# Two attention layers of a graph network: softmax parts moved earlier in the step order, masks stored from ACT's queue, one small stage merged, one normalisation rewritten

## The chip, the cores and the metric

The kernel runs on one core of one Trainium2 chip. The metric is the device time of one execution in microseconds (us). It is given as the median of the runs; durations inside the kernel come from one profiled execution.

A core has five engines that work side by side and wait for each other through semaphores: PE (matrix products), DVE (elementwise work and reductions), ACT (activations, here also the row by row scaling), POOL (here mostly the issue of indirect gathers) and SP (here only the issue of transfers). A transfer that an engine issues stands in that engine's queue, so what comes after it there waits until it is issued.

## The reference

The program is two layers of a graph network on 6250 nodes and 100,000 edges sorted by destination. Layer 0 has two graph convolutions, a linear attention mixer and a mixture of experts. Layer 1, which the change touches, has two graph attention convolutions (the first with 4 heads, the second with 1), a batch norm between them, a second mixer and a second mixture of experts. The part that matters is the attention convolution and its batch norm:

```python
def gat_conv(x, src, dst, W, a_src, a_dst, b, concat):
    n = x.shape[0]
    H, C = a_src.shape
    h = (x @ W).reshape(n, H, C)
    es = jnp.einsum('nhc,hc->nh', h, a_src)[src]
    ed = jnp.einsum('nhc,hc->nh', h, a_dst)[dst]
    e = jax.nn.leaky_relu(es + ed, negative_slope=0.2)
    m = jax.ops.segment_max(e, dst, num_segments=n)
    p = jnp.exp(e - m[dst])
    z = jax.ops.segment_sum(p, dst, num_segments=n)
    alpha = p / z[dst]
    out = jax.ops.segment_sum(h[src] * alpha[:, :, None], dst, num_segments=n)
...
h = gat_conv(x, src, dst, W0, a_src0, a_dst0, b0, concat=True)
h = batchnorm(h, gamma0, beta0)
h = jax.nn.elu(h)
h = gat_conv(h, src, dst, W1, a_src1, a_dst1, b1, concat=False)
```

## The kernel before

The program is a row of stages, each a block with one instruction stream per engine; a block ends when all of its streams have ended. Four stages matter here: `stage_mix1_tops` (column maxima for the mixer), `stage_gat` with 4 heads ("the first attention loop"), `stage_bn_project` (normalises the sums, takes batch statistics, projects), and `stage_gat` with 1 head ("the second attention loop"). An attention stage has a preparation and a loop.

**The loop.** The edges stand in 832 steps of 128 edges that go to one block of 128 nodes; 16 steps are a chunk, so there are 52 chunks. For each step POOL gathers 128 rows (L2154) into one of 64 slots, where it waits for the product of the step 60 to 64 before (`multiplied`, once in 4 steps). ACT scales the row by its softmax weight, one instruction for each head (L2246). PE multiplies it with a one-hot matrix (L2214) into one of four PSUM banks (`BANKS`), which it may fill again when DVE has added the old content. DVE adds the bank to the node sums in `acc` (L2076); each add also waits for the one before it, since both may go to the same node block. DVE also makes the one-hot matrices, 8 at a time (`make_hot`, L2053).

**The running softmax of a chunk** must be complete before ACT scales the chunk's first row. It goes back and forth between the engines: PE turns the scores of the gathered rows (`turn_es`, L2168), DVE takes maxima within steps (`local_maxima`, L2000 to L2008), PE turns four columns (`turn_strip`, L2174), DVE scans across the steps (`across_steps`, L2016 to L2032), ACT takes an exponential of how much a running maximum grew (`keep`, L2225), PE turns two columns back (`turn_columns`, L2180), DVE subtracts the maxima (`shift_scores`, L2037 to L2049), ACT exponentiates (L2229), PE turns the result (`turn_p`, L2187) and ACT puts it beside the rows (`place`, L2233). At a chunk's start the sums of the node block must be scaled down by how much the maximum grew: PE spreads the factor over the partitions (`spread_loss`, L2193, into `x_loss`) and DVE multiplies (`correct`, L2060). All turned pieces and `x_loss` lie in one PSUM bank, `x`. Because of that `turn_es` waits until the last correction is done (`corrected`), and `spread_loss` waits for `placed`.

**What sets the order.** Each engine's stream is written out: during chunk c the parts for chunk c + 1 stand at fixed steps j. A fifth strand, `side`, puts one block of the mixer's work at each chunk's end on all engines (`Mix1Context` in the first loop, `Mix1Output` in the second).

**The preparation.** SP loads the step records' destinations (`loaded`). DVE derives three masks, 7 groups of 128 steps. SP stores the masks into `record` in 21 transfers (L2122), and behind them in its queue stores the 7 pieces that DVE makes (L2125) and brings the node values for the next ones (L2116, two buffers). DVE may start on piece g only when its node values are there and everything of piece g - 2 has landed (`rec_out`). When all has landed, ACT zeroes `acc` (L2237, whose memory holds the masks) and the loop can start. POOL waits for `loaded`, issues 7 small gathers (`carry`, L2149) and then starts on the rows.

**The normalisation.** In `stage_bn_project` POOL multiplies each block's own rows by a share (L2770), DVE adds the sums times a reciprocal in four instructions per block, one for each head (L2715), PE turns the block and DVE takes statistics of the turned chunk two before (L2701).

## Time and profile before

| what | value |
|---|---|
| median of 3 runs | 6883.64 us (6882.8 to 6887.04) |
| time of the profiled execution | 6877.34 us |
| its span, first to last instruction | 6875.6 us |
| PE, DVE, POOL, ACT busy | 67%, 59%, 52%, 33% of the span |
| first attention loop, first to last add of DVE | 3479.4 to 4659.9 us |
| second attention loop, first to last add of DVE | 4902.7 to 6010.7 us |

The profiled execution lies 6.3 us below the median, and 1.7 us of it lie outside the span. The busy shares are means over stages with different limits, so they say nothing on a single stage. In a timeline row the columns are start, duration, engine (a q behind it means its instruction queue), line, operation, output from inputs, how many instructions were merged, and in brackets the idle time of the engine just before, with what ended it. In a table of waits the columns are who waited for whom, the total in us, how many times, and the longest wait.

### The profile page before, as it was taken

The numbers are of one execution on the slowest core, as the hardware profiler recorded it, in microseconds if no ns is written. First come the engines' busy times: TensorE is split into PE (matmuls) and PEld (weight loads), VectorE is DVE, ScalarE is ACT, GpSimd is POOL, SyncE is SP. The second block draws the span as 40 slices with busy tenths as digits, with TensorE's granted clock in tenths as the row PEclk, the third lists the DMA queues.
The fourth block names the chain that finished last, engine by engine and source line by source line (L and its number), as shares of the span: only waits on it lengthen the run. The fifth ranks groups of instructions, "written<-read, shape, count | busy, mean of one in ns | idle before, by whom it ended". The sixth has DMA issues, their size and how long they took to land. (4 is left out here: it accounts for less than half of the span.)

```text
span 6875.6 us, 84993 instructions
## 1 busy us (share of the span) xinstructions
PE 4580.9 (67%) x16998; PEld 3135.5 (46%) x16999; DVE 4026.9 (59%) x12711; ACT 2235.2 (33%) x7857; POOL 3551.1 (52%) x3658
## 2 busy tenths in 40 slices
PE   7467777665556576995456666665366666676599
PEld 7344555444444464663234444443244444433366
DVE  8755566555555564334377777777577777763010
ACT  0023333210000012221167777775344444432122
POOL 0177777637777732221566666644677767401222
PEclk9778888877777787997778888877677778787799
DMA  4143333323333332333644444422544444231321
GB/s 164 31 124 111 110 111 111 93 88 104 104 104 104 104 101 86 76 76 100 164 124 112 110 111 110 112 74 78 116 129 126 126 121 122 75 102 37 107 34 24
DMA packets 406887, 689.76 MB, mean 100 GB/s; under 512 B 88167, under 2 KB 286931, under 8 KB 405056
## 3 DMA queue, kind: packets, MB, share of 16 engines
q0 software_dynamic: 183760, 466.73, 25.8%
q1 hardware_dynamic: 222832, 219.92, 10.5%
q8 instruction: 85, 1.39, 0.1%
q14 instruction: 210, 1.72, 0.1%
HBM read 558.32 MB, written 116.41 MB: 98 GB/s over the span
## 5 line engine op out<-in xcount | busy, mean ns | idle before, releaser
L2154 POOL DMA_INDIRECT gat_rows<-table,src_idx x1664 | 1590.4, 956 | 702.2 <-issue 451.8
L438 POOL DMA_INDIRECT conv_rows<-table,tile_src x1568 | 1499.8, 957 | 687.5 <-issue 467.9
L472 PE MATMUL conv_part<-conv_rows,conv_hot 128*128 x3328 | 1091.8, 497 | 690.9 <-POOLq L431 620.9
L2214 PE MATMUL gat_bank<-gat_rows,gat_hot 128*128 128x264 f32 (+1 forms) x3328 | 1244.3, 517 | 224.3 <-ACT gat_rows L2246 205.5
L472 PEld LDWEIGHTS conv_part<-conv_rows,conv_hot 128*128 128x128 f32 x3328 | 822.2, 256 | 970.2 <-issue 813.6
L509 DVE TENSOR_TENSOR acc<-acc,conv_part 128x256 f32 x1664 | 701.4, 422 | 842.2 <-PE conv_part L472 717.7
L2246 ACT ACTIVATE gat_rows<-gat_rows 128x64 f32<-128x64 f32 (+1 forms) x4160 | 1155.1, 366 | 0.2
L2076 DVE TENSOR_TENSOR acc<-acc,gat_bank 128x264 f32 (+1 forms) x1664 | 703.1, 423 | 465.1 <-PE gat_bank L2214 330.3
L2214 PEld LDWEIGHTS gat_bank<-gat_rows,gat_hot 128*128 128x128 f32 x3328 | 729.8, 245 | 512.5 <-ACT gat_rows L2246 391.5
L496 DVE TENSOR_SCALAR conv_hot<-iota,lane,weight 128x128 f32<-128x128 f32 x1664 | 449.0, 360 | 5.7 <-PEq L91 5.7
L1365 ACT ACTIVATE mid_xt<-mid_pt 128x512 f32<-128x512 f32 x49 | 29.1, 595 | 1095.0 <-PE mid_pt L1202 1094.9
L2053 DVE TENSOR_SCALAR gat_hot<-iota,lane 128x128 f32<-128x128 f32 x1664 | 355.7, 303 | 0.3 <-DVE acc L1985 0.2
L789 ACT ACTIVATE mix_sq<-mix_kv 128x64 f32<-128x64 f32 x800 | 164.4, 270 | 561.2 <-PE mix_kv L752 561.2
L2168 PE MATMUL gat_x<-ident,gat_rows 128*64 128x128 f32 (+1 forms) x104 | 35.8, 344 | 429.5 <-DVE acc L2060 319.2
L1606 POOL DMA_INDIRECT x<-experts_y,experts_ids x64 | 100.3, 1568 | 394.2 <-DVE experts_y L1721 384.5
L3140 POOL DMA_INDIRECT out<-experts_y,experts_ids x56 | 86.3, 1542 | 380.6 <-ACT experts_y L3212 380.6
L2225 ACT ACTIVATE gat_kept_share<-gat_grown 1x4 f32<-1x4 f32 (+1 forms) x102 | 20.7, 203 | 747.9 <-DVE gat_grown L2032 747.9
L2168 PEld LDWEIGHTS gat_x<-ident,gat_rows 128*64 128x64 f32 (+1 forms) x104 | 12.2, 118 | 473.0 <-issue 361.8
L1642 PE MATMUL experts_py<-experts_w,xn 128*128 128x256 f32 x1024 | 222.3, 379 | 0.0
L1632 PE MATMUL experts_ph<-experts_xt,experts_w 128*128 128x512 f32 x512 | 221.7, 594 | 0.0
L3185 PE MATMUL experts_py<-experts_wd,experts_ht 128*128 x896 | 205.3, 393 | 10.1 <-issue 10.1
L224 PE MATMUL prep_psC<-prep_blk_hot,prep_lane_hot 128*128 128x98 f32 x1564 | 187.6, 279 | 29.6 <-DVE prep_blk_hot L289 29.6
(535 smaller groups left out, 6637.0 us busy)
## 6 DMA issues: line engine op xcount, KB each, us to landing
gat_rows<-table,src_idx POOLq DMA_INDIRECT x1664, 2.8
conv_rows<-table,tile_src POOLq DMA_INDIRECT x1568, 2.8
experts_w<-in_L_ffn_w SPq DMA_DIRECT2D x16, 1024.0 KB, 11.2
table<-acc SPq DMA_DIRECT2D x14, 896.0 KB, 4.9
gat_rec<-record SPq DMA_DIRECT2D x52, 160.2 KB
experts_x<-slots SPq DMA_DIRECT2D x8, 1032.0 KB, 5.9
slots<-zeros SPq DMA_DIRECT2D x8, 1024.0 KB, 14.7
experts_wd<-in_L_ffn_Wd POOLq DMA_DIRECT2D x8, 1024.0 KB
```

The source lines that it names most:

```text
L438: nc.gpsimd.indirect_dma_start(out=rows[:, t % RINGT, :], out_offset=None, in_=table, in_offset=bass.IndirectOffsetOnAxis(ap=k.tile_src[:, ...
L472: nc.tensor.matmul(part[j % BANKS][:, 0:D], hot[:, h, j, :], rows[:, bass.ds(slots[j], 1), :].rearrange("p a d -> p (a d)"), start=True, s ...
L496: last = nc.vector.tensor_scalar(hot[:, h, j, :], k.iota[:, :], k.lane[:, bass.ds(s + j, 1)], weights[:, bass.ds(s + j, 1)], ALU.is_equal, ...
L509: nc.vector.tensor_tensor(a, a, part[j % BANKS][:, 0:D].unsqueeze(1), ALU.add).then_inc(added, 1)
L1632: last = nc.tensor.matmul(ph[f % 4][:, 0:HW], w1_sb[:, h, c, f * P:(f + 1) * P], xt[:, c, half * HW:(half + 1) * HW], start=(c == 0), stop ...
L1642: last = nc.tensor.matmul(py[t % 2][:, 0:D], ht[:, f, t * P:(t + 1) * P], w2_sb[:, h, f, :], start=(f == 0), stop=(f == FC - 1))
L2053: last = nc.vector.tensor_scalar(hot[:, n % 2, j, :], k.iota[:, :], k.lane[:, G * n + j:G * n + j + 1], None, ALU.is_equal)
L2076: nc.vector.tensor_tensor(to, to, bank[j % BANKS][:, 0:ROW].unsqueeze(1), ALU.add).then_inc(added, 1)
L2154: nc.gpsimd.indirect_dma_start(out=rows[:, s % SLOTS, :], out_offset=None, in_=table, in_offset=bass.IndirectOffsetOnAxis(ap=k.src_idx[:, ...
L2214: nc.tensor.matmul(bank[s % BANKS][:, 0:ROW], hot[:, s // G % 2, s % G, :], rows[:, s % SLOTS, :], start=True, stop=True).then_inc(multipl ...
L2246: nc.scalar.activation(row[:, h, 0:W - 2], row[:, h, 0:W - 2], ACT.Copy, scale=row[:, h, W - 2:W - 1]).then_inc(scaled, 1)
L3185: last = nc.tensor.matmul(py[(t + h) % 2][:, 0:D], ht[:, f, t * P:(t + 1) * P], wd_sb[:, bass.ds(experts[t], 1), f * D:(f + 1) * D].rearra ...
```

## The change

It has five parts.

1. In the loops the softmax parts of chunk c stand at a step number relative to the chunk's first step, 16c, on all three engines (`due`). `turn_es` and `local_maxima` move from 14 and 15 steps ahead to 18, `across_steps` from 10 to 15, `shift_scores` from 7 to 12, ACT's exponential from 4 to 9 and `place` from 1 to 5. Those of chunk 1 run ahead of the loop.
2. `x_loss` moves from the shared bank `x` to unused columns of bank 0. `turn_es` no longer waits for `corrected`, `spread_loss` no longer waits for `placed` but stands behind the wait for its bank, and `correct` waits for the first product of the chunk.
3. The 21 mask stores go from SP's queue to ACT's, which is idle there. POOL gathers 4 rows before it waits for `loaded`.
4. `stage_mix1_tops` is no stage of its own any more; its instructions run at the head of the first attention stage.
5. In the normalisation each block takes one product over 256 columns in place and one addition, instead of four fused instructions over 64 columns.

```diff
-        x_loss = x[:, 3 * P + 2:3 * P + 2 + H]
+        x_loss = bank[0][:, 3 * P:3 * P + H]
...
+        def due(s, offset):
+
+            c, rest = divmod(s - offset, CHUNK)
+            return c if rest == 0 and 1 <= c < NC else None
...
                 def correct(c, blk):
-                    dve.wait_ge(loss_spread, c)
+                    dve.wait_ge(multiplied, CHUNK * c + 1)
                     dve.wait_ge(added, CHUNK * c)
...
+                def softmax(s):
+                    for offset, part in ((-18, local_maxima), (-15, across_steps), (-12, shift_scores)):
+                        c = due(s, offset)
+                        if c is not None:
+                            part(c)
+                for s in range(-CHUNK, 0):
+                    softmax(s)
+                for n in range(GROUPS):
+                    add_parts(n, lambda j: softmax(G * n + j))
...
-                sp.wait_ge(masked, 1)
-                for g in range(SG):
-                    for at, m, w in ((2 * P, reset, P + 1), (3 * P + 1, first_mask, P), (4 * P + 1, last_mask, P)):
-                        sp.dma_start(pieces[g, :, :, at:at + w], m[:, g, :].unsqueeze(1).to_broadcast([P, H, w])).then_inc(rec_out[g], 16)
...
                 for s in range(G * GROUPS):
+                    if s == EARLY_ROWS:
+                        pool.wait_ge(loaded, 16)
+                        for g in range(SG):
+                            nc.gpsimd.indirect_dma_start(out=carry[:, g, :], out_offset=None, in_=pair_table,
+                                                         in_offset=bass.IndirectOffsetOnAxis(ap=dst_i[:, g, 1:2], axis=0)).then_inc(carried, 16)
...
                     if c:
                         pe.wait_ge(placed, c)
-                    if c > 1:
-                        pe.wait_ge(corrected, c - 1)
...
                     pe.wait_ge(loss_done, c)
-                    pe.wait_ge(placed, c + 1)
-                    nc.tensor.matmul(x_loss, hot[0:1, 0, 0, :], loss[:, c % 2, :], start=True, stop=True).then_inc(loss_spread, 1)
+                    nc.tensor.matmul(x_loss, hot[0:1, 0, 0, :], loss[:, c % 2, :], start=True, stop=True)
...
+                    for offset, turn in ((-18, turn_es), (-13, turn_strip), (-10, turn_columns), (-7, turn_p)):
...
+                side.act_first(act)
+                act.wait_ge(masked, 1)
+                for g in range(SG):
+                    for at, m, w in ((2 * P, reset, P + 1), (3 * P + 1, first_mask, P), (4 * P + 1, last_mask, P)):
+                        act.dma_start(pieces[g, :, :, at:at + w], m[:, g, :].unsqueeze(1).to_broadcast([P, H, w])).then_inc(rec_out[g], 16)
...
+                    for offset, part in ((-11, keep), (-9, exponentiate), (-5, place)):
...
+                        each = rz[:, b, :].unsqueeze(2).to_broadcast([P, HEADS, WH])
+                        nc.vector.tensor_tensor(sums[:, b, :, 0:WH], sums[:, b, :, 0:WH], each, ALU.mult).then_inc(alone, 1)
+                    for b in blocks(c):
                         dve.wait_ge(owned, b + 1)
-                        for h in range(HEADS):
-                            to = whole[:, c % 2, b % QB, h * WH:(h + 1) * WH]
-                            last = nc.vector.scalar_tensor_tensor(out=to, in0=sums[:, b, h, 0:WH], scalar=rz[:, b, h:h + 1], in1=to,
-                                                                  op0=ALU.mult, op1=ALU.add)
-                        last.then_inc(divided, 1)
+                        dve.wait_ge(alone, b + 1)
+                        to = whole[:, c % 2, b % QB, :].rearrange("p (h d) -> p h d", h=HEADS)
+                        nc.vector.tensor_tensor(to, to, sums[:, b, :, 0:WH], ALU.add).then_inc(divided, 1)
...
-            stage_mix1_tops(nc, k, m)
```

PE in one chunk of the first loop, before. `gat_bank<-gat_rows` are the steps' products, `gat_bank` or `gat_x` from `gat_loss` is the spread product, `gat_x<-...` with the others are the turns of the softmax:

```order
L2193 MATMUL gat_x<-gat_loss,gat_hot 128x4
L2214 MATMUL gat_bank<-gat_rows,gat_hot 128x264
L2168 MATMUL gat_x<-ident,gat_rows 64x128
L2214 MATMUL gat_bank<-gat_rows,gat_hot 128x264 x5
L2174 MATMUL gat_x<-ident,gat_upto 1x64
L2174 MATMUL gat_x<-ident,gat_local 1x64
L2174 MATMUL gat_x<-ident,gat_rec 1x64 x2
L2214 MATMUL gat_bank<-gat_rows,gat_hot 128x264 x3
L2180 MATMUL gat_x<-ones,gat_entering 64x1
L2181 MATMUL gat_x<-ones,gat_ahead 64x1
L2214 MATMUL gat_bank<-gat_rows,gat_hot 128x264 x5
L2187 MATMUL gat_x<-ident,gat_pq 128x64 x2
```

PE in the same place, now:

```order
L2188 MATMUL gat_bank<-gat_loss,gat_hot 128x4
L2215 MATMUL gat_bank<-gat_rows,gat_hot 128x264 x3
L2170 MATMUL gat_x<-ident,gat_upto 1x64
L2170 MATMUL gat_x<-ident,gat_local 1x64
L2170 MATMUL gat_x<-ident,gat_rec 1x64 x2
L2215 MATMUL gat_bank<-gat_rows,gat_hot 128x264 x3
L2176 MATMUL gat_x<-ones,gat_entering 64x1
L2177 MATMUL gat_x<-ones,gat_ahead 64x1
L2215 MATMUL gat_bank<-gat_rows,gat_hot 128x264 x3
L2183 MATMUL gat_x<-ident,gat_pq 128x64 x2
L2215 MATMUL gat_bank<-gat_rows,gat_hot 128x264 x5
L2164 MATMUL gat_x<-ident,gat_rows 64x128
```

The turn of the scores (`gat_x<-ident,gat_rows`) stood behind the chunk's first product; now it stands behind the fourteenth, for the chunk after the next, and the other three turns stand 3 to 5 products earlier.

ACT in one chunk of the first loop, before (4 instructions of `gat_rows<-gat_rows` are one step):

```order
L2246 ACTIVATE gat_rows<-gat_rows 128x64 x36
L2225 ACTIVATE gat_kept_share<-gat_grown 1x4
L2246 ACTIVATE gat_rows<-gat_rows 128x64 x16
L2229 ACTIVATE gat_pq<-gat_pq 64x256
L2246 ACTIVATE gat_rows<-gat_rows 128x64 x12
L2233 ACTIVATE gat_rows<-gat_x 128x64x2
```

ACT in the same place, now:

```order
L2259 ACTIVATE gat_rows<-gat_rows 128x64 x24
L2226 ACTIVATE gat_kept_share<-gat_grown 1x4
L2259 ACTIVATE gat_rows<-gat_rows 128x64 x8
L2230 ACTIVATE gat_pq<-gat_pq 64x256
L2259 ACTIVATE gat_rows<-gat_rows 128x64 x16
L2234 ACTIVATE gat_rows<-gat_x 128x64x2
L2259 ACTIVATE gat_rows<-gat_rows 128x64 x16
```

The small exponential went from behind step 8 to behind step 5, the large one from behind step 12 to behind step 7, and four steps of scaling now follow the placing.

SP in the preparation of the first attention stage, now. Before, the 21 mask stores stood between the second and the third of these rows:

```order
L2114 DMA acc<-steps_dst 128x7x129
L2117 DMA acc<-node 128x1024 x2
L2122 DMA record<-acc 512x1x256
L2117 DMA acc<-node 128x1024
L2129 DMA gat_rec<-record 64x641 x2
```

The pieces that DVE makes now come right behind the node values in SP's queue, and the masks are in another.

## Rows read from the trace of the kernel before

**Rows 1.** The corrections of DVE: source view of L2060, first loop, second loop.
```profile
L2060 DVE SCALAR_TENSOR_TENSOR acc<-gat_x,acc x51: 431/432/434, 3500.5 to 4648.7; 128x264 f32 x51
...
L2060 DVE SCALAR_TENSOR_TENSOR acc<-gat_x,acc x51: 408/427/428, 4920.3 to 6000.4; 128x258 f32 x51
```

**Rows 2.** Table of waits, first loop, 3700 to 4500 us.
```profile
DVE acc L2076 <- PE gat_bank L2214: 130.0, 224, 1.2
...
PE gat_x L2168 <- DVE acc L2060: 92.6, 35, 3.3
```

**Rows 3.** Timeline of DVE in one chunk of the first loop.
```profile
3944.03 0.43 DVE L2076 TENSOR_TENSOR acc<-acc,gat_bank 128x264 f32 x1 [0.21 <-DVE acc L2076]
3944.38 0.40 DVE L2016 COPY gat_strip<-gat_x 1x256 f32<-1x256 f32 x1
...
3946.63 0.43 DVE L2076 TENSOR_TENSOR acc<-acc,gat_bank 128x264 f32 x1
3946.98 1.65 DVE L2053 TENSOR_SCALAR gat_hot<-iota,lane 128x128 f32<-128x128 f32 x8
...
3949.58 0.34 DVE L2037 SCALAR_TENSOR_TENSOR gat_shift<-gat_rec,gat_x,gat_local 64x128 f32<-64x128 f32 x1
...
3950.75 0.41 DVE L2076 TENSOR_TENSOR acc<-acc,gat_bank 128x264 f32 x1
```

**Rows 4.** Timeline of ACT in the same chunk.
```profile
3931.10 8.68 ACT L2246 ACTIVATE gat_rows<-gat_rows 128x64 f32<-128x64 f32 x36
3946.63 0.20 ACT L2225 ACTIVATE gat_kept_share<-gat_grown 1x4 f32<-1x4 f32 x1 [6.85 <-DVE gat_grown L2032]
```

**Rows 5.** Timeline of PE in the same chunk (two instructions are one step).
```profile
3938.24 2.45 PE L2214 MATMUL gat_bank<-gat_rows,gat_hot 128*128 128x264 f32 x10
...
3953.80 2.13 PE L2214 MATMUL gat_bank<-gat_rows,gat_hot 128*128 128x264 f32 x4
```

**Rows 6.** Table of waits, second loop, 5500 to 5900 us.
```profile
PE gat_x L2168 <- DVE acc L2060: 73.8, 19, 4.3
...
DVE acc L2076 <- PE gat_bank L2214: 45.7, 74, 1.3
```

**Rows 7.** Busy times 5100 to 5200 (length, PE, PEld, DVE, ACT, POOL, clock, DMA share, GB/s).
```profile
5100.00:5200.00 100.00, 63.69 (x213) 42.02 (x214) 73.92 (x270) 49.85 (x115) 75.74 (x80) 0.74 0.47 129
```

**Rows 8.** Timeline of the second attention stage's preparation.
```profile
4844.25 1.24 POOL L2149 DMA_INDIRECT gat_carry<-pair,acc  x1 [19.46 <-DMA acc<-steps_dst]
...
4857.02 10.04 SPq L2122 DMA_DIRECT2D record<-acc  x21
```

**Rows 9.** First attention stage: timeline; DMA's tenths 3380 to 3462; queue shares 3355 to 3480.
```profile
3357.20 0.16 DVE L2315 TENSOR_REDUCE tops_most<-mixer_mk 128x1 f32<-128x4 f32 x1 [17.21 <-PEq L91]
...
3360.99 0.36 SPq L2113 DMA_DIRECT2D acc<-steps_dst  x1
...
3378.46 38.90 SPq L2122 DMA_DIRECT2D record<-acc  x21
...
3432.58 1.61 DVE L1977 TENSOR_TENSOR_SCAN acc<-acc,gat_carry 128x128 f32<-128x128 f32 x4 [44.55 <-DMA acc<-node]
...
3464.64 10.98 ACT L2237 ACTIVATE acc<-before 128x12936 f32<-128x12936 f32 x1 [104.31 <-DMA record<-acc]
...
DMA  9999999999999999999999997899999999998837
...
q0 software_dynamic: 3296, 8.68, 26.0%
```

**Rows 10.** Timeline of the normalisation, one chunk of 4 blocks.
```profile
4703.36 4.68 DVE L2715 SCALAR_TENSOR_TENSOR bn_whole<-acc,bn_rz,bn_whole 128x64 f32<-128x64 f32 x16
4703.77 2.42 POOL L2770 TENSOR_TENSOR bn_whole<-bn_own,bn_qz 128x256 f32<-128x256 f32 x4 [3.38 <-PE bn_pt L2795]
```

**Rows 11.** Timeline of POOL's gathers beside DVE's preparation of the masks.
```profile
3377.86 1.33 POOL L2154 DMA_INDIRECT gat_rows<-table,src_idx  x1 [0.30 <-issue]
...
3388.42 0.95 POOL L2154 DMA_INDIRECT gat_rows<-table,src_idx  x1 [0.30 <-issue]
```

More of the change, by code:

```diff
@@ L1849 @@
 NEVER = -2.0 ** 100
+EARLY_ROWS = 4
 assert GROUPS * G % CHUNK == 0 and GROUPS * G <= SPAD
@@ L1940, in settle @@
                     dve.wait_ge(prep, p_v.n)
+                side.dve_first(dve)
                 dve.wait_ge(loaded, 16)
@@ L2085, in _ @@
                 dve.wait_ge(zeroed, 1)
[L2086 to L2105 removed]
+                def softmax(s):
[7 more added lines that the diff above has]
+                    add_parts(n, lambda j: softmax(G * n + j))
+                    if n + 2 < GROUPS:
+                        make_hot(n + 2)
+                    if n % 2 and n // 2 <= side.LAST:
+                        side.dve(dve, n // 2, n // 2)
                 side.dve_end(dve)
@@ L2199, in _, with softmax @@
                 side.pe_start(pe)
+                def softmax(s):
+                    for offset, turn in ((-18, turn_es), (-13, turn_strip), (-10, turn_columns), (-7, turn_p)):
+                        c = due(s, offset)
+                        if c is not None:
+                            turn(c)
+                for s in range(-CHUNK, 0):
+                    softmax(s)
                 for c in range(NC):
-                    more = c + 1 < NC
                     for j in range(CHUNK):
@@ L2239, in _, with softmax @@
                 place(0)
+                def softmax(s):
+                    for offset, part in ((-11, keep), (-9, exponentiate), (-5, place)):
+                        c = due(s, offset)
+                        if c is not None:
+                            part(c)
+                for s in range(-CHUNK, 0):
+                    softmax(s)
                 for c in range(NC):
-                    more = c + 1 < NC
                     act.wait_ge(placed, c + 1)
@@ L2246, in _ @@
                             nc.scalar.activation(row[:, h, 0:W - 2], row[:, h, 0:W - 2], ACT.Copy, scale=row[:, h, W - 2:W - 1]).then_inc(scaled, 1)
-                        for at, work in ((8, keep), (12, exponentiate), (15, place)):
-                            if more and j == at:
-                                work(c + 1)
+                        softmax(CHUNK * c + j)
                     if c <= side.LAST:
```

96 lines of the change are left out of this document (37 added, 59 removed).

## The prediction, written before the changed kernel ran

> **What bounds the kernel now.** The page's busy shares are means over stages, so I start from the source view of the corrections [rows 1], which beats once per chunk. Look at the first and the last start. In the first loop 51 corrections lie from 3500.5 to 4648.7, so one chunk takes 1148.2 / 50 = 22.96 us. In the second they lie from 4920.3 to 6000.4: 21.60 us.
>
> Next comes the table of waits of the first loop [rows 2]. DVE waits for a product 224 times in 800 us, 130.0 us in all. About 0.21 us of each is the least gap that even two adds in a row show, the first row of [rows 3], so 130.0 - 224 x 0.21 = 83 us are lost in 800 / 22.96 = 34.8 chunks: 2.4 us each. Everything else in a chunk is DVE's own work, 22.96 - 2.4 = 20.6 us. That is the floor to which better order alone can bring it.
>
> Why is the product late? The timeline of ACT [rows 4] shows it idle for 6.85 us ahead of the small exponential, until DVE's scan ends; the scaled rows of the next steps stand behind it in ACT's stream. A step's row takes 8.68 / 9 = 0.965 us there (36 instructions are 9 steps), 15.4 us for 16 steps, so ACT has time enough but gets its inputs late. PE loses another 92.6 / 35 = 2.6 us per chunk at `turn_es`, which waits for the correction [rows 2]. A step of PE takes 2.45 / 5 = 0.49 us at its upper clock level, 2.13 / 2 = 1.06 us at the lower [rows 5]; both occur within this one chunk, the lower at its end.
>
> In the second loop [rows 6] PE waits 73.8 / 19 = 3.9 us per chunk at `turn_es`, and DVE loses 45.7 - 74 x 0.21 = 30 us in 400 / 21.6 = 18.5 chunks, 1.6 us each. Its floor is 21.6 - 1.6 = 20.0 us. POOL has one too: it issued 80 gathers in 100 us [rows 7], 1.25 us each, 20.0 us for 16.
>
> **First loop, parts 1 and 2.** `turn_es` no longer waits for the correction, and nobody waits for it soon: `local_maxima` stands 18 steps ahead. I follow one new chunk from its correction at t = 0. The correction lasts as long as an add, 0.47 with its gap. Two adds follow at 0.64 apart (0.43 + 0.21) [rows 3], then `across_steps`, which spans 3944.38 to 3946.63 = 2.25 us. It starts at 0.47 + 0.64 + 0.35 = 1.46 and ends at 3.71. Three adds start at 3.71, 4.35 and 4.99, then `shift_scores` (1.17 us, from 3949.58 to 3950.75) runs 5.34 to 6.51. ACT's large exponential follows until about 6.9, and the row of step 8 stands right behind it. So ACT scales steps 8 to 14 by 6.9 + 7 x 0.965 = 13.6, plus 0.15 for `place`: 13.8. DVE, if nothing held it, would add step 14 at 6.51 + 9 x 0.64 + 1.3 for one `make_hot` (1.65 less the overlap) = 13.6. The product still takes 0.49 to 1.06 and the hand-over 0.21, so this add is 0.9 to 1.5 us late. This is the new last wait: a chunk starts late, ACT runs behind the exponential, and DVE meets it at the chunk's end. I take 1.5, because the rows at a chunk's end show the lower clock level [rows 5]. Period 20.6 + 1.5 = 22.1, gain 50 x 0.86 = **43 us**. Bounds: 21.5 with the upper level (73 us), and no gain if ACT's pauses only move.
>
> The new wait of `correct` for the chunk's first product costs nothing: behind it on DVE stand the adds, the first of which needed that product anyway, and DVE's side work ahead of it takes longer than PE's next product. `x_loss` in bank 0 is one product of 4 columns, as before; behind the bank's wait it can start only when step 12's add is done, long before.
>
> **Second loop.** PE's 3.9 us go, and ACT's late rows with them (one instruction per step there). DVE's floor and POOL's are both 20.0. Two engines with equal floors and a ring of 64 slots between them rarely both reach theirs, so I take 20.2. Gain 50 x 1.4 = **70 us**; bounds 80 (20.0) and 0 (a POOL slowed to 1.35 us per gather).
>
> **Second preparation, part 3.** POOL now issues 4 gathers in the 19.46 us in which it waited for the destinations [rows 8], which is 4 x 1.25 = 5 us of its work; the seven `carry` gathers behind them come about 1 us later. SP's stores take 10.04 us there [rows 8] and go to an idle ACT, so DVE's pieces come earlier. But the second chunk's scores need 48 rows, and POOL paces these: 44 x 1.25 behind the carries. The loop's first corrections stay within 4 us of where they are. I count **0**.
>
> **First preparation, parts 3 and 4.** The merged stage's 3357.20 to 3360.99 is time between two blocks [rows 9]: 3.8 us go. Its maxima lie beside waits for transfers. SP's 21 mask stores take 38.90 us of issue there, 4 times what they take in the second stage, and the next node values stand behind them, so DVE is idle for 44.55 us and `acc` is zeroed at 3464.64 [rows 9]. This looks as if 35 us were to be had. But look at the row of DMA's tenths: the engines are full from 3380 to 3462, 9 in nearly every slice. SP waits because they are full. The same bytes must land before the zeroing, whoever issues them. What does leave this stretch are gathers: 26.0% of 16 engines in 125 us went to gathers, 64 of them rows: 0.26 x 125 / 64 = 0.5 us each. Four go into the idle time ahead (2 us), and if the zeroing comes 8 us sooner, six fewer lie before it (3 us). Total **10 us**, with bounds of 4 and 40 (all of SP's issue).
>
> The Trainium skill, "DMA: Bandwidth & Descriptors", section "Issuing engines are not separate DMA queues", speaks against this part: transfers issued from several engines share the same 16 DMA engines, and only the issuing time is saved. By that rule alone the gain would be the 4 us of the lower bound, and the forecast 6 us higher.
>
> **Normalisation, part 5.** 16 fused instructions take 4.6 us [rows 10]. Eight of 256 columns start 0.35 apart if alone (the 264-column add to its successor, 3946.63 to 3946.98) [rows 3]: 2.8 us. POOL's product, 2.42 us per chunk, runs beside them. It costs them between nothing and all of its 2.42; I take 1.5, as they are now longer and more often wait for it. 4.6 - 4.3 = 0.3 us, times 49 / 4 = 12 chunks: **4 us**, bounds +22 and -7.
>
> **Sum.** 43 + 70 + 10 + 4 = 127 us. The profiled execution took 6877.3, so 6750.3. It lies 6.3 us below the median of the runs, so 6756.6 on the median, rounded 6757.
>
> **Rivals.**
> - ACT paces the first loop as before: its idle time moves from the small to the large exponential, with rows behind it just as late. For it speaks that step 8's row stands right behind the exponential; against it that PE's wait is gone and the parts start 3 to 5 steps sooner. Gain 10 + 4 + 70 = 84, time 6800.
> - PE keeps the lower clock level through more of a chunk, since it still pauses while DVE runs `across_steps` and `shift_scores`. Products of 1.06 us behind ACT's make add 14 and the maxima behind it later: 22.8 in the first loop, 20.9 in the second. Gain 8 + 35 + 14 = 57, time 6827.
> - All hand-overs are hidden: 21.5 and 20.0, and the mask stores really ran one after the other: 73 + 80 + 35 + 4 = 192, time 6692.
> - It doesn't do what it says: the order was never the limit, each wait is replaced by another as long: about 6884.
> - Slower: POOL. Beside DVE's mask preparation eight gathers take 3388.42 - 3377.86 = 10.56 us, 1.32 each [rows 11], against 1.25 in the second loop with DVE 74% busy [rows 7]. A DVE without pauses may slow POOL's issue. The point is 21.6 / 16 = 1.35 us per gather in the second loop and 22.96 / 16 = 1.435 in the first; above both the kernel is slower. At 1.44, chunks take 23.04 in both: 4 + 72 - 14 = 62 more, time 6946. Against it: DVE's adds read one operand from PSUM, and it would go from 74% to 79% only.
>
> The Trainium skill, "SBUF — State Buffer", section "SBUF: two separate sides", says that DVE and GpSimd share a port pair as an exclusive lock. By that rule gathers are held up beside instructions of DVE with two operands in SBUF or in a fast mode, not beside the adds. The trace agrees, with 1.32 and 1.25, and the share of such instructions doesn't change in a chunk.
>
> **How the numbers follow.** Forecast 0.58; the fast case 0.09; ACT as before 0.13; the clock 0.10; no effect 0.05; slower 0.05. The range 6700 to 6830 takes in the forecast with its bounds, ACT and the clock, and leaves out no effect, slower and most of the fast case, some 0.18. A measurement of this kernel can tell 0.2%, 14 us, from no change. Faster: 0.58 + 0.09 + 0.13 + 0.10 = 0.90; same 0.05; slower 0.05.
>
> **What would show it.** The corrections' spacing, 22.1 and 20.2. In the table of waits PE's line for the correction is gone and ACT's wait stands at the large exponential, 2 to 3 us per chunk; DVE still waits for products late in the chunk. In the second loop POOL issues without long waits for slots. The zeroing starts near 3455, with DMA's tenths still at 9 up to it; at 3430 the fast case would be right. A chunk of the normalisation takes 5.5 instead of 5.8 us. It is wrong if the first loop's spacing stays above 22.8, or POOL's gathers come over 1.3 us apart.

## The result and the profile after

The changed kernel takes 6759.18 us, median of 4 runs (6757.48 to 6760.28), beside 6883.22 us (4 runs, 6876.68 to 6887.04) for the kernel before: 0.9821 of it, with an interval of 0.9804 to 0.9838. The forecast was 6757. Its span in the profiled execution is 6756.9 us against 6875.6, so 118.7 us went. Here is where, from the first and last corrections of each loop. The first fence is the source view of `correct` in the changed kernel (now L2068), asked for each loop alone: minimum, median and maximum in ns, then the first and last start.

```profile
L2068 DVE SCALAR_TENSOR_TENSOR acc<-gat_bank,acc x51: 431/433/434, 3489.6 to 4583.9; 128x264 f32 x51
...
L2068 DVE SCALAR_TENSOR_TENSOR acc<-gat_bank,acc x51: 404/427/428, 4848.2 to 5880.2; 128x258 f32 x51
```

| stretch | before | after | change | forecast |
|---|---|---|---|---|
| start to the first correction of loop 1 | 3500.5 | 3489.6 | -10.9 | -10 |
| first loop, 50 chunks | 1148.2 (22.96 each) | 1094.3 (21.89) | -53.9 | -43 |
| between the loops | 271.6 | 264.3 | -7.3 | -4 |
| second loop, 50 chunks | 1080.1 (21.60) | 1032.0 (20.64) | -48.1 | -70 |
| behind the last correction | 875.2 | 876.7 | +1.5 | 0 |
| sum | | | -118.7 | -127 |

The columns of before come from [rows 1]. The total hit the forecast to 2 us, and that is luck in part. Two terms missed in opposite directions, by 11 and 22 us; the span shrank by 8 us less than forecast; and the 6.3 us that were added for the distance from the profiled execution to the median did not come back (the profiled execution took 6758.59). The rest of this section shows the two terms.

The table of waits of the first loop, 3700 to 4500 us, answers [rows 2] (who waited for whom, total, times, longest):

```profile
ACT gat_kept_share L2226 <- DVE gat_grown L2040: 168.7, 36, 5.3
...
PE gat_bank L2215 <- DVE acc L2084: 100.4, 47, 3.1
DVE acc L2084 <- PE gat_bank L2215: 88.5, 178, 0.9
...
ACT gat_pq L2230 <- DVE gat_pq L2053: 26.5, 36, 0.8
```

PE's wait for the correction is gone. DVE's wait for products, less 0.21 us each, is 88.5 - 178 x 0.21 = 51 us in 36.5 chunks: 1.4 us per chunk instead of 2.4. But ACT's large wait has not moved to the large exponential: it still stands at the small one, 168.7 / 36 = 4.7 us per chunk, and the large one has 0.7.

The timeline of DVE in one chunk, against [rows 3]; the correction's start is t = 0:

```profile
3929.43 0.43 DVE L2068 SCALAR_TENSOR_TENSOR acc<-gat_bank,acc 128x264 f32 x1 [0.55 <-issue]
...
3933.22 0.43 DVE L2084 TENSOR_TENSOR acc<-acc,gat_bank 128x264 f32 x1
...
3936.02 0.41 DVE L2084 TENSOR_TENSOR acc<-acc,gat_bank 128x264 f32 x1
...
3940.52 0.43 DVE L2084 TENSOR_TENSOR acc<-acc,gat_bank 128x264 f32 x1 [0.90 <-PE gat_bank L2215]
3941.37 0.43 DVE L2084 TENSOR_TENSOR acc<-acc,gat_bank 128x264 f32 x1 [0.42 <-PE gat_bank L2215]
...
3944.29 0.43 DVE L2084 TENSOR_TENSOR acc<-acc,gat_bank 128x264 f32 x1 [0.53 <-PE gat_bank L2215]
```

And ACT in the same chunk, against [rows 4]:

```profile
3933.22 0.20 ACT L2226 ACTIVATE gat_kept_share<-gat_grown 1x4 f32<-1x4 f32 x1 [4.55 <-DVE gat_grown L2040]
3933.33 2.00 ACT L2259 ACTIVATE gat_rows<-gat_rows 128x64 f32<-128x64 f32 x8
3936.06 0.42 ACT L2230 ACTIVATE gat_pq<-gat_pq 64x256 f32<-64x256 f32 x1 [0.73 <-DVE gat_pq L2053]
3936.38 3.91 ACT L2259 ACTIVATE gat_rows<-gat_rows 128x64 f32<-128x64 f32 x16
...
3940.36 3.91 ACT L2259 ACTIVATE gat_rows<-gat_rows 128x64 f32<-128x64 f32 x16
```

The adds behind the scan and behind the shift start at t = 3.79 and 6.59, where the walk had 3.71 and 6.51. Step 14's row is the third of the last four; it is scaled at 3940.36 + 3 x 0.965 = 3943.26, t = 13.8, as forecast. Its add (the last of the fence) starts at t = 14.86, 1.26 us behind the 13.6 at which DVE would have been there. The largest single gap, 0.90 us, is at step 9, whose product stands behind the turn of the large exponential's result. So the chunk is DVE's 20.6 us and 1.3 of lateness.

PE's rows of steps 8 and 14, with the turn between steps 8 and 9, and the granted clock beside them (the third column from the end, where 1.00 is 2.4 GHz and 0.50 is 1.2 GHz):

```profile
3937.57 1.22 PE L2215 MATMUL gat_bank<-gat_rows,gat_hot 128*128 128x264 f32 x2 [0.88 <-ACT gat_rows L2259]
3938.73 0.47 PE L2183 MATMUL gat_x<-ident,gat_pq 64*128 64x64 f32 x2
...
3943.46 0.68 PE L2215 MATMUL gat_bank<-gat_rows,gat_hot 128*128 128x264 f32 x2 [0.16 <-ACT gat_rows L2259]
```
```profile
3939.00:3940.00 1.00, 1.00 (x4) 0.78 (x4) 0.62 (x3) 1.00 (x6) 0.70 (x2) 0.50 0.38 106
...
3943.00:3945.00 2.00, 1.57 (x7) 0.85 (x6) 1.19 (x5) 2.00 (x10) 1.48 (x2) 1.00 0.34 82
```

Here the chunk's last steps run at the upper level, 0.68 us for a step, and the lower level lies in its middle, from 3931 to 3941, behind a pause in which PE waited 2.57 us for DVE's adds. Step 8 takes 1.22 us there, so add 9 is late by the lower level as well as by the exponential. Over the whole loop the change lowered the granted clock. Busy times from 3600 to 4500 us (length, PE, PEld, DVE, ACT, POOL, clock, DMA share, GB/s), before and then after:

```profile
3600.00:4500.00 900.00, 614.97 (x2071) 376.20 (x2071) 669.83 (x2442) 645.85 (x2694) 593.82 (x626) 0.81 0.42 110
```
```profile
3600.00:4500.00 900.00, 665.10 (x2173) 405.14 (x2171) 697.01 (x2550) 678.39 (x2829) 654.69 (x656) 0.73 0.44 116
```

The second loop's table of waits, 5500 to 5900 us, against [rows 6], and the gathers of 5000 to 5600 us (busy, mean ns, idle before by releaser):

```profile
PE gat_bank L2215 <- DVE acc L2084: 93.5, 23, 5.5
...
DVE acc L2084 <- PE gat_bank L2215: 34.0, 84, 2.5
...
PEld gat_x L2164 <- DMA gat_rows<-table,src_idx: 17.0, 11, 2.7
```
```profile
L2152 POOL DMA_INDIRECT gat_rows<-table,src_idx x469 | 458.4, 977 | 142.9 <-issue 127.4 <-PE gat_bank L2215 15.5
```

PE now waits for gathered rows at `turn_es`, 11 times in some 19 chunks; its longer waits, the first line, are for adds, that is for a free bank. POOL issues without a pause: what idle time it has are gaps of at most 0.3 us. So POOL sets this loop, as the forecast had it, yet not at 1.25 us per gather: in the 600 us of the last line it issued 469, 1.279 us each, and over the 300 us from 4950 on 232, 1.293 each. Sixteen take 20.5 to 20.7 us. Before, while POOL had no slots to wait for, it was 397 in 500 us (4900 to 5400), 1.26 each:

```profile
L2154 POOL DMA_INDIRECT gat_rows<-table,src_idx x397 | 379.5, 956 | 121.0 <-issue 112.7 <-PE gat_bank L2214 8.2
```

The first preparation, against [rows 9]:

```profile
3357.44 0.36 SPq L2114 DMA_DIRECT2D acc<-steps_dst  x1
```
```profile
3375.43 61.56 ACTq L2240 DMA_DIRECT2D record<-acc  x21
3453.17 10.98 ACT L2243 ACTIVATE acc<-before 128x12936 f32<-128x12936 f32 x1 [92.56 <-DMA record<-acc]
```

The stage starts 3.6 us sooner, and from its first load to the zeroing it takes 95.7 us instead of 103.7.

### The profile page after: what moved, and what is told of

It is laid out like the page before. It is cut to its first block and busy times, and to the rows that moved or that the text cites. A ratio compares the mean times of both kernels' runs of the same rounds, so it can differ in the third digit from the quotient of the medians.

```text
span 6756.9 us, 84817 instructions
## 1 busy us (share of the span) xinstructions
PE 4612.7 (68%) x16998; PEld 3151.0 (47%) x16999; DVE 4007.9 (59%) x12613; ACT 2232.4 (33%) x7857; POOL 3626.1 (54%) x3658
## 5 line engine op out<-in xcount | busy, mean ns | idle before, releaser
L2152 POOL DMA_INDIRECT gat_rows<-table,src_idx x1664 | 1652.3, 993 | 610.3 <-issue 447.9
L2215 PE MATMUL gat_bank<-gat_rows,gat_hot 128*128 128x264 f32 (+1 forms) x3328 | 1318.0, 536 | 554.7 <-DVE acc L2084 379.7
L2215 PEld LDWEIGHTS gat_bank<-gat_rows,gat_hot 128*128 128x128 f32 x3328 | 758.5, 255 | 895.5 <-DVE acc L2084 574.1
L2226 ACT ACTIVATE gat_kept_share<-gat_grown 1x4 f32<-1x4 f32 (+1 forms) x102 | 20.7, 203 | 647.6 <-DVE gat_grown L2040 647.6
L1642 PEld LDWEIGHTS experts_py<-experts_w,xn 128*128 128x128 f32 x1024 | 194.0, 190 | 26.5 <-issue 0.5
L224 PEld LDWEIGHTS prep_psC<-prep_blk_hot,prep_lane_hot 128*128 128x128 f32 x1564 | 180.7, 194 | 36.9 <-DVE prep_blk_hot L289 36.9
## 6 DMA issues: line engine op xcount, KB each, us to landing
experts_x<-slots SPq DMA_DIRECT2D x8, 1032.0 KB, 6.0
```

The lines of the kernel that those rows point to most:

```text
L224: last = nc.tensor.matmul(psC[:, 0:2 * NB], lane_hot[:, h, t, :], blk_hot[:, h, t, :, :].rearrange("p a b -> p (a b)"), start=False, stop= ...
L1642: last = nc.tensor.matmul(py[t % 2][:, 0:D], ht[:, f, t * P:(t + 1) * P], w2_sb[:, h, f, :], start=(f == 0), stop=(f == FC - 1))
L2152: nc.gpsimd.indirect_dma_start(out=rows[:, s % SLOTS, :], out_offset=None, in_=table, in_offset=bass.IndirectOffsetOnAxis(ap=k.src_idx[:, ...
L2215: nc.tensor.matmul(bank[s % BANKS][:, 0:ROW], hot[:, s // G % 2, s % G, :], rows[:, s % SLOTS, :], start=True, stop=True).then_inc(multipl ...
```

## The experiments

Twelve runs were made in three batches, each on one chip with the kernel before beside it. Batches 1 and 3 ran on the same chip, batch 2 on another; the chip of the result's runs (batch 0 in the table) is not on record. The kernel before took 6870.8, 6882.9 and 6869.3 us in them, so totals are compared within a batch or on the same chip, and stretches from the profile are preferred. There is one more reason for that. In batch 3 three kernels with the same code ahead of the first attention stage began it at 3356.0, 3365.1 and 3361.7 us; a total carries up to 9 us that no edit made. "Load to zeroing" below is from the stage's first load (`steps_dst`) to ACT's zeroing of `acc`.

| kernel | batch | median us | ratio to before (interval) | loop 1, per chunk | loop 2, per chunk | load to zeroing, first stage |
|---|---|---|---|---|---|---|
| before, result's run | 0 | 6883.22 | 1 | 22.96 | 21.60 | 103.7 |
| changed, result's run | 0 | 6759.18 | 0.9821 (0.9804 to 0.9838) | 21.89 | 20.64 | 95.7 |
| exp_later | 1 | 6674.45 | 0.9713 (0.9697 to 0.9730) | 20.58 | 20.64 | 85.3 |
| exp_sooner | 1 | 6811.95 | 0.9912 (0.9896 to 0.9929) | 22.72 | 21.02 | 86.8 |
| old_offsets | 1 | 6752.97 | 0.9831 (0.9815 to 0.9848) | 22.36 | 20.40 | 87.0 |
| masks_on_sp | 1 | 6752.07 | 0.9829 (0.9813 to 0.9846) | 21.87 | 20.51 | 95.5 |
| after_again | 2 | 6759.66 | 0.9822 (0.9805 to 0.9838) | 21.86 | 20.69 | 97.7 |
| bn_fused | 2 | 6767.43 | 0.9834 (0.9817 to 0.9850) | 21.86 | 20.64 | 95.6 |
| hot_between | 2 | 6695.67 | 0.9729 (0.9713 to 0.9745) | 21.05 | 20.15 | 98.1 |
| hot_between_exp_later | 2 | 6616.07 | 0.9615 (0.9599 to 0.9631) | 19.51 | 20.17 | 95.5 |
| before_again | 3 | 6871.43 | 1.0003 (0.9991 to 1.0014) | 22.87 | 21.60 | 94.8 |
| after_third | 3 | 6745.25 | 0.9819 (0.9790 to 0.9847) | 21.88 | 20.66 | 85.6 |
| masks_on_sp_again | 3 | 6760.04 | 0.9840 (0.9812 to 0.9869) | 21.89 | 20.66 | 95.6 |
| no_early_rows | 3 | 6748.97 | 0.9824 (0.9796 to 0.9853) | 21.84 | 20.54 | 84.2 |

**What holds the first loop: ACT's two exponentials two steps later.**

```diff
-                    for offset, part in ((-11, keep), (-9, exponentiate), (-5, place)):
+                    for offset, part in ((-9, keep), (-7, exponentiate), (-5, place)):
```

> ACT's small exponential 2 steps later (9 ahead) and the large one 2 steps later (7 ahead), nothing else. Theory: in the first loop DVE is late because the rows of steps 8 to 14 stand behind the large exponential. Two of them now fit into ACT's wait ahead of it, row 14 is ready about 1.9 us sooner, DVE is late by nothing or little: a chunk of 20.6 to 20.9 us instead of 21.89, 50 to 65 us in all; the second loop stays at 20.6 because POOL sets it; total 6695 to 6710. Rival: DVE waits because PE runs at its lower clock level or waits for banks; then a chunk stays at 21.9 and the total at 6759.

A chunk of the first loop fell from 21.88 to 20.58 us, which is DVE's own work. The table of waits of DVE, 3700 to 4400 us:

```profile
DVE acc L2084 <- DVE acc L2084: 62.8, 297, 0.2
...
DVE acc L2084 <- PE gat_bank L2215: 17.7, 75, 0.6
```

Of the 17.7 us, 75 x 0.21 = 15.8 are the least gap between adds; some 2 us in 700 are left. ACT scaled two more steps in its idle time:

```profile
3914.32 0.20 ACT L2226 ACTIVATE gat_kept_share<-gat_grown 1x4 f32<-1x4 f32 x1 [3.22 <-DVE gat_grown L2040]
3914.43 2.00 ACT L2259 ACTIVATE gat_rows<-gat_rows 128x64 f32<-128x64 f32 x8
3917.16 0.42 ACT L2230 ACTIVATE gat_pq<-gat_pq 64x256 f32<-64x256 f32 x1 [0.72 <-DVE gat_pq L2053]
```

The exponential still starts 6.6 us behind the correction (3910.61), but steps 8 and 9, which stood behind it in the changed kernel, are now scaled ahead of it. The second loop did not move. The total was lower than expected (6695 to 6710), but the changed kernel itself takes 6745 us on this chip (after_third), so the edit is worth about 71 us. POOL is at its pace here too: from 3700 to 4400 us it issued 540 gathers, 1.30 us each and 20.7 for 16, without waits for slots. DVE and POOL are both at their pace in this run.

**The opposite: the large exponential one step sooner.**

```diff
-                    for offset, part in ((-11, keep), (-9, exponentiate), (-5, place)):
+                    for offset, part in ((-11, keep), (-10, exponentiate), (-5, place)):
```

> The large exponential one step sooner (10 ahead) and nothing else. Theory: one more row of 0.97 us stands behind it, so a chunk of the first loop takes 22.8 us instead of 21.9, total about 6805; second loop within 0.2 us. Rival (clock or banks): no change, 6759.

22.72 us, 0.84 more, for a row of 0.97. The second loop went to 21.02, more than the 0.2 that was allowed; why it moved stays open. The rival of both runs was the clock, so here is its reading in the same stretch, first with the exponentials later, then with the large one sooner:

```profile
3600.00:4500.00 900.00, 677.46 (x2296) 410.97 (x2297) 742.74 (x2709) 718.96 (x2999) 655.80 (x660) 0.80 0.43 117
```
```profile
3600.00:4500.00 900.00, 628.12 (x2083) 374.95 (x2083) 672.14 (x2454) 651.61 (x2718) 634.43 (x631) 0.74 0.41 111
```

With the exponential sooner the clock is 0.74, as in the changed kernel (0.73), and the chunk is 0.84 us longer: that is the row and not the clock. With the exponentials later the clock rose to 0.80 as well, so how much of those 1.3 us came from the two rows and how much from faster products is not shown. What is settled is the cause of the lateness: what counts is how many rows stand behind the exponential, not how far ahead it stands.

**The removed wait without the new steps.**

```diff
-                    for offset, part in ((-18, local_maxima), (-15, across_steps), (-12, shift_scores)):
+                    for offset, part in ((-14, local_maxima), (-10, across_steps), (-7, shift_scores)):
...
-                    for offset, turn in ((-18, turn_es), (-13, turn_strip), (-10, turn_columns), (-7, turn_p)):
+                    for offset, turn in ((-15, turn_es), (-10, turn_strip), (-7, turn_columns), (-2, turn_p)):
...
-                    for offset, part in ((-11, keep), (-9, exponentiate), (-5, place)):
+                    for offset, part in ((-8, keep), (-4, exponentiate), (-1, place)):
```

> The parts stand at their old steps (14, 10, 7 on DVE; 15, 10, 7, 2 on PE; 8, 4, 1 on ACT), with the spread factor in bank 0 and no wait for the correction; the rest as in the change. Theory: the removed wait was only PE's, with ACT's late rows behind both exponentials as before, so the first loop gets at most 10 of its 54 us (22.75 or more per chunk); in the second, PE's 3.9 us of waiting were partly DVE's lateness, so 10 to 30 of 48 us. Total 6790 to 6840. Rival: the wait for the correction was the limit and the new steps add nothing: 6759.

Both theories missed. The bank and the wait alone give 0.5 to 0.6 us of the 1.07 per chunk in the first loop, more than expected, and the new steps the other half (22.36 to 21.88). The granted clock is 0.71 here from 3600 to 4500 us, so it fell with the removed wait and not with the new steps. In the second loop they give everything: 20.40 us. There the new steps bring nothing and rather cost a little; the chunk with them was 20.51 to 20.66 on the same chip. Its table of waits, 5500 to 5900 us, has no line in which PE waits for a correction, and DVE's own wait is small:

```profile
PE gat_bank L2215 <- ACT gat_rows L2259: 30.9, 49, 0.8
...
DVE acc L2084 <- PE gat_bank L2215: 28.4, 79, 1.1
```

28.4 - 79 x 0.21 = 12 us in 400. POOL issues without a pause here as well, but faster than in the changed kernel. Its gathers of 5000 to 5600 us:

```profile
L2152 POOL DMA_INDIRECT gat_rows<-table,src_idx x475 | 455.8, 960 | 144.7 <-issue 138.6 <-PE gat_bank L2215 6.1
```

475 in 600 us are 1.263 us each, 20.2 for 16, and one takes 960 ns instead of 977, though the chunk is shorter. So it is the new step order, and not a shorter chunk, that slowed POOL. The place shows in the changed kernel's trace: of all that its gathers of this stretch last beyond 0.946 us each, 12.9 of 15.6 us fall 14 to 18 us behind the correction, where `local_maxima`, one add, `make_hot` and the mixer's block now follow each other. With the old steps the maxima stand apart, behind step 2, and the same place holds 2.2 of 7.3 us.

**The mask stores in SP's queue**, twice, the second time beside both kernels on one chip:

```diff
+                sp.wait_ge(masked, 1)
+                for g in range(SG):
+                    for at, m, w in ((2 * P, reset, P + 1), (3 * P + 1, first_mask, P), (4 * P + 1, last_mask, P)):
+                        sp.dma_start(pieces[g, :, :, at:at + w], m[:, g, :].unsqueeze(1).to_broadcast([P, H, w])).then_inc(rec_out[g], 16)
...
-                act.wait_ge(masked, 1)
-                for g in range(SG):
-                    for at, m, w in ((2 * P, reset, P + 1), (3 * P + 1, first_mask, P), (4 * P + 1, last_mask, P)):
-                        act.dma_start(pieces[g, :, :, at:at + w], m[:, g, :].unsqueeze(1).to_broadcast([P, H, w])).then_inc(rec_out[g], 16)
```

> The 21 mask stores back in SP's queue, nothing else. Theory: the DMA engines are full, so the issuing queue matters little: the zeroing of the sums comes 1 to 4 us later than 3453, total 6760 to 6763. Rival: the order in SP's queue was the cost: the zeroing 8 us or more later, total 6767 or more.

> The mask stores on SP's queue again, the rest as changed, on the same chip as both kernels. The earlier run had 95.5 us from the first load to the zeroing where three others of its chip had 85.3 to 87.0. If the queue is the cause, this run is 7 to 10 us longer than the changed kernel and within 3 of the kernel before; if full DMA engines are, it is 0 to 3 us longer.

> The kernel before itself, as the other end for this chip: from the first load of the step records to the zeroing 103 us if this chip is like the one of the result, about 94 if it is like the one on which the later exponentials ran (there the changed order took 85 to 87).

> The changed kernel itself on the same chip. By the theory that the DMA engines are full and the queue of the mask stores matters little, the two kernels' stretch from the first load to the zeroing differs by 6 to 9 us and the stretch with the masks on SP's queue is within 3 us of this one.

Load to zeroing is 95.6 us with the stores on SP, 94.8 in the kernel before, and 85.6 on ACT's queue; in batch 1, on the same chip, 95.5 against 85.3 to 87.0. The queue alone is worth 9 to 10 us there, and my theory of full engines, which allowed 1 to 4 us, is wrong. Yet the engines are as full in both. The transfers' view over 65 us from about 1 us behind the first mask store, first with ACT's queue (from 3375), then with SP's (from 3384); tenths, GB/s, and each queue's share of 16 engines:

```profile
DMA  8999999999999999999999999999999999999999
GB/s 207 259 217 213 228 202 203 190 311 403 360 293 241 290 336 275 276 373 380 253 287 375 338 246 179 222 277 380 388 319 270 379 349 324 215 233 236 282 319 306
DMA packets 17989, 18.58 MB, mean 286 GB/s; under 512 B 1306, under 2 KB 15711, under 8 KB 17988
...
q1 hardware_dynamic: 4659, 6.71, 39.8%
q10 hardware_dynamic: 11088, 5.52, 37.7%
q0 software_dynamic: 2241, 6.34, 31.2%
```
```profile
DMA  7999999999999999999999999998999999969979
...
DMA packets 16719, 16.94 MB, mean 261 GB/s; under 512 B 1261, under 2 KB 14571, under 8 KB 16719
...
q1 hardware_dynamic: 14472, 10.62, 70.4%
q0 software_dynamic: 2247, 6.32, 34.9%
```

A third queue (q10) is there, the shares add up to 109% instead of 105%, and the same engines move 286 GB/s instead of 261. A tenth of 9 says that packets were under way, not that no more could be moved. Whether the rate rises because three queues are mixed, or because of the order in which the pieces now come, these runs don't tell apart.

In the second stage the queue is worth nothing to the loop: from its load to its first correction batch 3 has 79.0 us with either queue (4756.6 to 4835.6 and 4775.9 to 4854.9), though the zeroing comes 39.9 us behind the load instead of 46.7. That POOL's rows set it is argued; the next run bears it out.

**POOL's four early gathers.**

```diff
-EARLY_ROWS = 4
+EARLY_ROWS = 0
```

> POOL waits for the destinations before its first gather, the rest as changed. Theory: 4 gathers of 0.5 us of all DMA engines go back into the full stretch, so the zeroing of the first loop comes 1 to 3 us later; in the second loop, which POOL paces, everything comes 4 to 5 us later. Total +5 to +8 us. Rival: the seven small gathers were held up by the early ones, so nothing changes.

The total is 3.7 us above the changed kernel's on the same chip (two executions each), less than the 5 to 8 expected and too little to tell from no change. The zeroing came 1.4 us sooner, not later. In the second stage the row that was fifth starts at 4771.82 in the changed kernel, and here the first one at 4771.77: four gathers, 5 us, are lost, and load to first correction is 82.4 us instead of 79.0, near the 4 to 5 us expected. But this run's loop was 6 us shorter, with no reason that I can name, so the effect on the end stays open.

**The normalisation's fused instructions again.**

```diff
-                        each = rz[:, b, :].unsqueeze(2).to_broadcast([P, HEADS, WH])
-                        nc.vector.tensor_tensor(sums[:, b, :, 0:WH], sums[:, b, :, 0:WH], each, ALU.mult).then_inc(alone, 1)
...
+                        for h in range(HEADS):
+                            to = whole[:, c % 2, b % QB, h * WH:(h + 1) * WH]
+                            last = nc.vector.scalar_tensor_tensor(out=to, in0=sums[:, b, h, 0:WH], scalar=rz[:, b, h:h + 1], in1=to,
+                                                                  op0=ALU.mult, op1=ALU.add)
```

> The normalisation with its 16 fused instructions again, the rest as in the change. Theory: 0.3 to 0.5 us per chunk of 4 blocks back, 4 to 6 us in all. Rival: POOL's product paces the stage beside either form, so nothing changes.

From the first loop's last correction to the second stage's load it is 194.0 us here and 185.9 in after_again: 8.1 us, twice the term. The result's two traces have a smaller difference, 191.4 against 186.0. A chunk of 4 blocks takes 5.8 us before and 5.1 in the changed kernel, 0.7 less where 0.3 was forecast; 12 of them make 8. The lines view of the changed kernel in that stretch shows what POOL pays (busy, mean ns, idle before):

```profile
L2783 POOL TENSOR_TENSOR bn_whole<-bn_own,bn_qz 128x256 f32<-128x256 f32 x49 | 43.9, 927 | 101.1 <-DMA bn_own<-table 86.2 <-PE bn_pt L2808 14.8
```
```profile
L2782 POOL TENSOR_TENSOR bn_whole<-bn_own,bn_qz 128x256 f32<-128x256 f32 x49 | 29.8, 636 | 121.0 <-DMA bn_own<-table 85.8 <-PE bn_pt L2807 35.1
```

POOL's product takes 927 ns beside the new instructions and 636 beside the fused ones. It still isn't what is late: DVE waits for it once in the stage, 4.1 us in after_again and 5.9 here.

**One-hot matrices between the adds.** DVE makes each one behind an add; PE waits for each.

```diff
-                    add_parts(n, lambda j: softmax(G * n + j))
-                    if n + 2 < GROUPS:
-                        make_hot(n + 2)
+                    def behind(j):
+                        if n and n + 1 < GROUPS:
+                            make_one(n + 1, j)
+                        softmax(G * n + j)
+                    add_parts(n, behind)
...
-                        if j % G == 0:
-                            pe.wait_ge(hot_ready, s // G + 1)
+                        pe.wait_ge(hot_ready, s + 1)
```

> DVE makes the one-hot matrices of the next group one at a time, one behind each add, instead of 8 in a row; PE waits for each. Theory A: the 0.21 us between two adds is idle and takes such an instruction, so DVE's work in a chunk falls by up to 16 x 0.2 = 3.2 us; but ACT's rows behind the large exponential still hold the first loop, 21.9 becomes 20.5 to 21.5. In the second loop POOL's gathers are held up beside long stretches of DVE without adds (mean 0.99 us instead of 0.946); shorter stretches bring the spacing from 1.29 towards 1.25 and the chunk from 20.6 to 20.0 to 20.4. Total 6690 to 6740. Rival B: the gathers are slowed by the transfers themselves, then the second loop stays at 20.6.

Both loops came out inside the bounds of theory A: 21.05 and 20.15. The timeline of DVE shows the idle 0.21 us between two adds filled (3912.51 to 3913.15 is the same 0.64 as before), and the gathers of 5000 to 5600 us came faster:

```profile
3912.51 0.43 DVE L2087 TENSOR_TENSOR acc<-acc,gat_bank 128x264 f32 x1
3912.86 0.28 DVE L2060 TENSOR_SCALAR gat_hot<-iota,lane 128x128 f32<-128x128 f32 x1
3913.15 0.43 DVE L2087 TENSOR_TENSOR acc<-acc,gat_bank 128x264 f32 x1
```
```profile
L2157 POOL DMA_INDIRECT gat_rows<-table,src_idx x477 | 455.6, 955 | 145.3 <-issue 133.1 <-PE gat_bank L2219 12.2
```

955 ns for one instead of 977, with more bytes moved by the same engines (131 GB/s instead of 128), so it is DVE's instructions that held them up, not the transfers. The changed kernel's trace of 5000 to 5600 us agrees, with each of the 469 gathers laid beside the DVE instructions that run during it: 232 that meet only adds, corrections, scans across the steps and shifts are together 0.4 us longer than 0.946 each; 108 that meet the mixer's instructions, or the one-hot matrices and the local maxima in one go, are together 13.5 us longer; the other 129 make up the remaining 1.6.

**Both.** One-hot matrices between the adds and the later exponentials together.

> Both edits: one-hot matrices between the adds, and ACT's two exponentials 2 steps later. With ACT's rows in time and DVE's work at 17.5 to 18.5 us, POOL's 16 gathers (20.0 to 20.6 us) set both loops: 20.0 to 20.6 in each, total 6640 to 6680. If DVE's floor had been no limit beside ACT's rows, the first loop stays at the 20.58 of the run with later exponentials and the total at 6675.

6616.07 us, 0.9615 of before (0.9599 to 0.9631), and 143.6 us below the changed kernel in the same batch. The first 28 chunks of the first loop take 19.1 us each, which is under the 20.0 to 20.6 expected, then 19.2 to 21.2, 20.1 on average. I had not counted that the loop begins with up to 64 rows gathered ahead; that these carry the first half is argued from the step in the spacing, not tested.

## Why the prediction was right, and where it was not

**The reading of what bounds the first loop was right.** DVE's own 20.6 us per chunk is what exp_later runs at, 20.58. The walk through one chunk came out within 0.1 us at each of its points, and the lateness of add 14, 0.9 to 1.5, was 1.26. I took the upper end because the chunk's last rows showed the lower clock level; that choice was the mis-sized term, 43 for 53.9 us. With the new order the last rows have the upper level (0.68 us for step 14), and 0.24 us in each of 50 chunks are those 11 us to within 1.

**The rival of the clock had the mechanism in part.** It said that PE would keep the lower level through more of a chunk. The granted clock did fall, from 0.81 to 0.73, and add 9 is late by it in part. But it fell in the chunk's middle and not at its end, and the chunk took 21.89 us and not the rival's 22.8.

**The term of the second loop was mis-sized:** 70 us for 48.1. The mechanism held: POOL sets the loop once PE's wait is gone, and old_offsets shows that the wait alone is what held it. The step that failed is to carry "80 gathers in 100 us, 1.25 each" over to the new order as POOL's floor. The row itself was sound: before, 1.26 holds over 500 us. With the new order a gather takes 1.28 to 1.29. It is not that DVE's pauses are gone: old_offsets has a chunk of 20.40 us and 1.263. The new order puts `local_maxima` beside the last `make_hot` and the mixer's block, and gathers are longer there. The rival on POOL named such a slowing, with 1.32 from [rows 11], but put it at a denser DVE; at 1.29 the forecast would have been 20.64 and 48 us.

The Trainium skill, "SBUF — State Buffer", section "SBUF: two separate sides", has DVE and GpSimd exclude each other at a shared port pair. The runs agree in this: the 232 gathers beside the adds, which read one operand from PSUM, and beside the short parts of the softmax are together 0.4 us longer, and the 108 beside stretches of the other instructions 13.5. What I made of it, that the share of such instructions in a chunk doesn't change, was true and not enough: they stand closer together, and hot_between, which has as many of them but singly, brings the gather down to 955 ns.

**The first preparation: right size, wrong reason.** That 10.9 us came where 10 were forecast is luck. I gave the queue nothing and the early gathers 5 us. The runs give the queue 9 to 10 us and the early gathers none there. With the 3.6 us of the merged stage, 8.0 us of the 95.7 against 103.7 make up the 11.5 that the zeroing moved. The step that failed is "SP waits because they are full. The same bytes must land, whoever issues them".

The Trainium skill, "DMA: Bandwidth & Descriptors", section "Issuing engines are not separate DMA queues", says the 16 engines are shared and only issuing time is saved. By that rule the queue would be worth almost nothing. Here the measurement decides: the stretch is 10 us shorter and the rate 286 GB/s instead of 261.

**The second preparation**: no change of more than 4 us in the first correction's place was forecast, 1.9 us it was (80.2 to 78.3 from the load). **The normalisation**: 4 forecast, 8.1 by bn_fused and 5.4 between the result's traces. The mis-sized term is the 0.3 us per chunk, which was 0.7: a chunk takes 5.1 us and not the 5.5 that were named as a sign.

**The signs to look for.** The spacing in the first loop (21.89 for 22.1) and the zeroing near 3455 (3453.2) came as written; the second loop's spacing, 20.64 for 20.2, did not. The wait at the large exponential did not: it is 0.7 us, and 4.7 remain at the small one. I had walked the chunk from the exponential on and not looked at what ACT does before it. That idle time was the next gain, and exp_later took it.

**The change as a whole** does what it says in its parts, yet gains little from its largest one: of the 102 us of the loops, the removed wait alone gives some 25 to 30 in the first and all of the second's. The new steps give some 24 in the first loop and cost 6 to 13 in the second.

## What to carry to other kernels

When parts of a recurrence are put into a hand-written stream, look at what stands behind each on its engine, not only at how far ahead it is: here two steps later for ACT's exponentials gained 1.3 us per chunk (with the clock's rise in it), and one step sooner cost 0.8. An engine's floor is read under one order of its neighbours' work and may not hold under another: here POOL's went from 1.26 to 1.29 us per gather when DVE's SBUF work was put together, and back to 1.26 when it was broken up. Short instructions put into the fixed gap between dependent ones cost nothing (1.6 us of one-hot matrices per 8 adds).

## What was not expected of the hardware

- The DMA engines showed 9 tenths of busy time at 261 GB/s and at 286 GB/s; a third queue went with the higher rate, and the stage was 10 us shorter.
- A gather of POOL took 0.946 us beside DVE's adds, 0.977 on average in the second loop with the maxima, the one-hot matrices and the mixer's block close together, 0.960 with the maxima apart, and 0.955 when the one-hot matrices stood singly.
- The granted clock of the first loop fell from 0.81 to 0.73 while the loop got faster, and two of ACT's instructions two steps later brought it back to 0.80.
- A 256-column product of POOL went from 636 to 927 ns when DVE's 64-column fused instructions became 256-column ones.
